# Second quantisation of a two-layer transformer kernel: the row maximum by a fold over four chunks, then two transposes instead of eight

## The chip, the cores and the metric

The kernel runs on one core of a Trainium2 chip. The metric is the device time of one execution in microseconds (us); lower is better. The core has TensorE (matrix products and transposes, results in PSUM), VectorE, ScalarE, GpSimd and the DMA queues of SyncE and ScalarE, all of them in order within themselves and tied together by semaphores that the kernel sets by hand.

## The reference

Two layers over a batch of 8 sequences of 256 tokens of width 128. Each layer is an attention part and a feed-forward part with residual sums. What the change touches is the feed-forward part of layer 0, whose second product takes a quantised input:

```python
def act_quant(x):
    scale = 127.0 / jnp.clip(jnp.max(jnp.abs(x), axis=-1, keepdims=True), 1e-05)
    return jnp.clip(jnp.round(x * scale), -128, 127) / scale

h = bit_linear(x, w1)                                # 128 -> 512
h = depthwise_conv1d(h.transpose(0, 2, 1), conv_w, conv_b)
h = jax.nn.silu(h.transpose(0, 2, 1))
return bit_linear(h, w2)                             # act_quant(h) @ quantised w2, 512 -> 128
```

The scale of a token is 127 over the largest magnitude of its 512 hidden values.

## The kernel before, in words

The host code only lays the inputs out. A pass of the loop handles three batches at once: stage 1 of batch t (layer 0 attention), stage 2 of batch t-1 (layer 0 FFN, layer 1 attention and experts) and the front of batch t+1 (norm, query and key projection, row scores). `iteration` on each engine writes the order out by hand. There are nine passes, t = 0 to 8; stage 2 runs in those of t = 1 to 8, stage 1 in those up to 7, the front in those up to 6. In the last pass stage 2 stands alone.

The hidden values of the FFN lie transposed: `hc` has 128 hidden channels on the partitions, and per partition 4 chunks (`HC`) of 256 tokens, so the 512 values of one token lie on 128 partitions in 4 chunks. The steps of stage 2 around the change are:

- VectorE `ffn_silu` (line 1201) finishes `hc` in two halves of two chunks each.
- TensorE `ffn_turn` (774) transposes the 8 blocks of 128x128 into the PSUM banks F[0] and F[1], one bank per 128 tokens. Tokens are now on the partitions.
- VectorE `ffn_quant2` reduces each bank to the largest magnitude (1207), clips it (1210), takes the reciprocal (1212) and makes `iv2` (1213) and the scale `s2` (1217).
- TensorE `ffn_scale` (781) turns and spreads `s2` back into F[0], ScalarE `ffn_out` (518) copies it to `q2b`, VectorE `ffn_round2` multiplies (1223) and rounds (1229) into `int2`.
- TensorE `ffn_down` (790) is the second product. VectorE `add2` (1238) adds the residual.

TensorE's order in a pass is: the input of the FFN, key scores 0 to 3 with pieces of `mix` between them, values 0, key scores 4 and 5, `ffn_turn`, values 1 (733), key scores 6 and 7 (711, 714), `ffn_scale`, values 2, `front` (656: the transposes of the next batch's normed input), half of values 3, `ffn_down`, the other half, `qk_proj` (670, 671) of the next batch, and then layer 1. The row scores of the next batch (686, 691) stand behind the first two expert groups. They wait for Q and K, whose rows SyncE's queue and ScalarE's copy from `parts` (266, 271, 478) once ScalarE and GpSimd have split the projection into three bf16 parts.

VectorE's order is: convolution, the statistics of the next batch's norm (`front`), `ffn_silu` twice, `front_apply` (1096, which waits for GpSimd's `l_rs`, line 387), `ffn_quant2`, `attn_out` half 0 (1137, 1141), `ffn_round2`, `add2`, and so on.

Of the kernel before, what the change touches and what calls it, by code (L numbers as in the profile page):

```python
# [17 lines left out]
ALU = mybir.AluOpType  # L18
ACT = mybir.ActivationFunctionType
AX = mybir.AxisListType  # L20

P = 128
B, S = 8, 256
T = S // P
# [11 lines left out]
HC = 4  # L36
# [24 lines left out]
         "st_ps": 8, "probs": 8, "pv_ps": NB, "rden": 2, "o_div": 2, "op_ps": 1, "x1": 1, "x1_kept": 1,  # L61
         "q1_max": 1, "q1_clip": 1, "q1_rec": 1, "q1_s": 1, "q1_inv": 1, "q1_big": 2, "q1_int": 1, "q1T_ps": 1, "q1b_ps": 1,
         "q1T_sb": 1, "q1b_sb": 1, "h_ps": 2, "h_sb": 2, "c_mid": HC, "c_left": HC, "c_all": HC, "th": 2, "silu": 2,
         "hT_ps": 2, "q2_max": 2, "q2_clip": 1, "q2_rec": 1, "q2_s": 1, "q2_inv": 1, "q2b_ps": 1, "q2b_sb": 1,
         "q2_big": T, "q2_int": T, "f_ps": T, "x2": T, "x2res": 1,
         "g_ps": 1, "g_sb": 1, "p_ps": 4, "p_sb": 4, "u_slot": 1, "m_ps": 1, "m_sb": 1,
         "x3T_ps": 1, "x3T_sb": 1, "a_ps": 1, "x3": T, "x4T_ps": 1, "x4T_sb": 1,
# [6 lines left out]
def layers_kernel(nc, a, out):  # L74
    ctx = ExitStack()
    with ctx:
        def sb(name, shape, dt=F32):
            return ctx.enter_context(nc.sbuf_tensor(name, shape, dt))
# [4 lines left out]
        sem = {n: ctx.enter_context(nc.semaphore(n)) for n in COUNT}  # L83
# [10 lines left out]
        def have(eng, name, b, k=None):  # L94

            n = COUNT[name]
            if isinstance(b, int):
                if b >= 0:
                    eng.wait_ge(sem[name], b * n + (n if k is None else k + 1))
            else:  # L100
                eng.wait_ge(sem[name], b * n + (n if k is None else k + 1))
# [62 lines left out]
        hc = sb("hc", [P, HC, S])  # L164
        th = sb("th_s", [P, HC, S])
        am2, cl2, rc2, s2, iv2 = (sb(n, [P, T]) for n in ("am2", "cl2", "rc2", "s2", "iv2"))
        q2b = sb("q2b", [P, S])
        int2 = sb("int2", [P, HC, S], BF16)
        x2 = sb("x2_s", [P, T, P])
        x2res = sb("x2res_s", [P, T, P])  # L170

# [283 lines left out]
        def _(act):  # L455
# [44 lines left out]
            def ffn_mid(b):  # L500
                for c in range(HC):
                    have(act, "h_sb", b, c // 2)
                    have(act, "hT_ps", b - 1)
                    have(act, "q2_big", b - 1)
                    nc.scalar.activation(hc[:, c, :], hs[:, c, 1:S + 1], ACT.Identity, bias=cb[:, c:c + 1],
                                         scale=cw[:, c, 1:2]).then_inc(sem["c_mid"], 1)
# [144 lines left out]
        def _(pe):  # L651
# [115 lines left out]
                    last.then_inc(sem["h_ps"], 1)  # L767

            def ffn_turn(b):
                have(pe, "silu", b)  # L770
                for t in range(T):
                    have(pe, "h_sb", b, t)
                    for c in range(HC):
                        last = pe.transpose(F[t][:, P * c:P * c + P], hc[:, c, P * t:P * t + P], ident[:, :])
                    last.then_inc(sem["hT_ps"], 1)

            def ffn_scale(b):
                have(pe, "q2_s", b)
                have(pe, "q2_max", b, 0)
                for t in range(T):  # L780
                    last = pe.matmul(F[0][:, P * t:P * t + P], s2[:, t:t + 1].broadcast_to([P, P]), ident[:, :],
                                     start=True, stop=True)
                last.then_inc(sem["q2b_ps"], 1)

            def ffn_down(b):
                have(pe, "q2_max", b)
                for t in range(T):
                    have(pe, "q2_int", b, t)
                    for c in range(HC):
                        last = pe.matmul(F[1][:, P * t:P * t + P], int2[:, c, P * t:P * t + P], w2q[:, P * c:P * c + P],  # L790
                                         start=(c == 0), stop=(c == HC - 1), skip_group_check=True)
                    last.then_inc(sem["f_ps"], 1)
# [283 lines left out]
        def _(dve):  # L1076
            v = nc.vector
# [119 lines left out]
            def ffn_silu(b, half):  # L1197

                cs = slice(2 * half, 2 * half + 2)
                have(dve, "th", b, half)  # L1200
                v.scalar_tensor_tensor(out=hc[:, cs, :], in0=th[:, cs, :], scalar=1.0, in1=hc[:, cs, :], op0=ALU.add,
                                       op1=ALU.mult).then_inc(sem["silu"], 1)

            def ffn_quant2(b):
                for t in range(T):
                    have(dve, "hT_ps", b, t)
                    v.tensor_reduce(am2[:, t:t + 1], F[t][:, :], AX.X, ALU.max, apply_absolute_value=True)\
                        .then_inc(sem["q2_max"], 1)
                have(dve, "q2_max", b)
                v.tensor_scalar(cl2[:, :], am2[:, :], 2 * Q_EPS, None, ALU.max).then_inc(sem["q2_clip"], 1)  # L1210
                have(dve, "q2_clip", b)
                v.reciprocal(rc2[:, :], cl2[:, :]).then_inc(sem["q2_rec"], 1)
                v.tensor_scalar(iv2[:, :], cl2[:, :], 0.5 / 127, wmean[:, 1:2], ALU.mult, ALU.mult)\
                    .then_inc(sem["q2_inv"], 1)
                have(dve, "q2_rec", b)
                have(dve, "q2b_ps", b - 1)
                v.tensor_scalar(s2[:, :], rc2[:, :], 127.0, None, ALU.mult).then_inc(sem["q2_s"], 1)

            def ffn_round2(b):
                have(dve, "q2b_sb", b)  # L1220
                for t in range(T):
                    cols = slice(P * t, P * t + P)
                    v.tensor_tensor(th[:, :, cols], hc[:, :, cols], q2b[:, None, cols].broadcast_to([P, HC, P]), ALU.mult)\
                        .then_inc(sem["q2_big"], 1)
                have(dve, "f_ps", b - 1)
                for t in range(T):
                    cols = slice(P * t, P * t + P)
                    have(dve, "q2_big", b, t)
                    v.tensor_scalar(int2[:, :, cols], th[:, :, cols], MAGIC, MAGIC, ALU.add, ALU.subtract)\
                        .then_inc(sem["q2_int"], 1)  # L1230
# [232 lines left out]
            def iteration(t, stage1=True, stage2=True, nxt=True, second=False):  # L1463
                if stage2:
                    ffn_take(t - 1)
                if second:
                    setup_rows()
                    dve.wait_ge(loaded["moe"], N_MOE)

                    step(v.tensor_scalar(gbh[:, :], gb[:, :], 0.5, None, ALU.add))  # L1470
                    dve.wait_ge(s_setv, setv[0])
                if stage2:
                    ffn_conv(t - 1, 0)
                    ffn_conv(t - 1, 1)
                    mix_in(t - 1)
                if nxt:
                    front(t + 1)
                if stage2:
                    ffn_silu(t - 1, 0)
                    ffn_silu(t - 1, 1)  # L1480
                if nxt:
                    front_apply(t + 1)
                if stage2:
                    ffn_quant2(t - 1)
                if stage1:
                    attn_out(t, 0)
                if stage2:
                    ffn_round2(t - 1)
                    add2(t - 1)
                    norm3(t - 1)  # L1490
                if stage1:
                    attn_out(t, 1)
                if stage2:
                    norm_apply("l3", x2, t - 1)
                    mix_out(t - 1)
                    attend(t - 1)
                if nxt:
                    values_in(t + 1)
                if stage1:
                    add1(t)  # L1500
                if stage2:
                    norm_apply("l4", x3, t - 1)
                if stage1:
                    ffn_norm(t)
                    norm_apply("l2", x1, t)
                if stage2:
                    route(t - 1, t + 1 if nxt else None, t if stage1 else None)
                    gate(t - 1, 3)
                    gate(t - 1, 4)
                    for c in (3, 4):  # L1510
                        gate_by_up(t - 1, c)
                        if nxt:
                            row_max(t + 1, c - 1)
                    for c in range(AHEAD, MC):
                        gate(t - 1, c)
                        if nxt:
                            row_max(t + 1, c - 1)
                        gate_by_up(t - 1, c)
                        if stage1 and c == AHEAD:
                            ffn_quant(t)  # L1520
                else:
                    ffn_max(t)
                    ffn_quant(t)
                    setup_sum_rows()
                    for k in range(8):
                        row_max(t + 1, k)
                if nxt:
                    max_parts(t + 1)
                if stage2:
                    finish(t - 1)  # L1530
# [70 lines left out]
```

## Time and profile before

| what | value |
|---|---|
| median of 3 runs | 493.51 us (493.16 to 496.73) |
| span of the profiled execution, first to last instruction | 489.1 us |
| TensorE matmul busy | 404.5 us, 83% |
| VectorE busy | 335.6 us, 69% |
| ScalarE busy | 175.2 us, 36% |
| GpSimd busy | 115.7 us, 24% |
| mean granted TensorE clock | 0.923 |

Busy shares are averages over stages with different limits. Which wait ends last in a stage is seen in the chain of waits and in the timelines. In those, a row shows the start, the duration (of all the instructions merged into it), the engine and line, what is written and read, and in brackets the idle time of the engine just before and what ended it. Matmuls overlap, so the distance from one start to the next is what a group of them costs the engine, not its duration.

### The profile page before, as it was taken

Reading aid. Unit: us, or ns where it says so; the run is one execution under the profiler, and the core shown is the slowest. Engines: PE = TensorE matmul, PEld = TensorE weight load, DVE = VectorE, ACT = ScalarE, POOL = GpSimd, SP = SyncE. Lnnn points to the kernel's source line nnn. Section 1 sums busy time; section 2 is a strip of 40 time slices with the busy share of each in tenths; the row PEclk is TensorE's granted clock in tenths of the full one; section 3 lists DMA queues with packets and bytes.
Section 4 is the critical chain, followed back from the end, with each engine's and each line's share of the span. In section 5 each row is a group of like instructions: output and inputs, shape, how many; then the busy total and the mean of one; then the engine's idle time right before and its main releaser. Section 6 shows DMA issues by size and latency. Waiting matters only on the chain.

```text
span 489.1 us, 14112 instructions
## 1 busy us (share of the span) xinstructions
PE 404.5 (83%) x5356; PEld 295.6 (60%) x5356; DVE 335.6 (69%) x1122; ACT 175.2 (36%) x378; POOL 115.7 (24%) x182
## 2 busy tenths in 40 slices
PE   3277978996999699969998799959995999875567
PEld 2245724774787368736875487727873677564446
DVE  4844366777787678775887578757876686677454
ACT  1211430542454235432545146414542353333023
POOL 4600030131413231231215041504131310130104
PEclk9999997899999889997999799969998899989579
DMA  4640075015001500070005200340015000000000
GB/s 136 181 137 3 3 97 157 6 26 76 1 14 24 77 2 12 7 83 7 12 0 68 28 8 5 44 52 0 12 22 53 0 13 3 2 1 12 0 1 13
DMA packets 25251, 17.09 MB, mean 35 GB/s; under 512 B 2945, under 2 KB 23937, under 8 KB 25217
## 3 DMA queue, kind: packets, MB, share of 16 engines
q1 hardware_dynamic: 22176, 12.96, 15.6%
q10 hardware_dynamic: 3040, 3.67, 3.6%
q8 instruction: 22, 0.36, 0.3%
q14 instruction: 13, 0.10, 0.1%
HBM read 9.02 MB, written 1.05 MB: 21 GB/s over the span
## 4 chain that ended last, share of the span: by engine, by line
PE 50%; issue 14%; DMA 11%; DVE 10%; SPq 9%; ACT 2%; POOL 2%; DVEq 0%; POOLq 0%; ACTq 0%
DMA K<-parts_s 10%; PE F L891 6%; PE A L714 4%; PE M L859 4%; PE A L691 4%; PE A L711 3%; SPq L266 3%; SPq L271 3%; PE M L818 3%; PE O L733 3%; PE F L859 3%; PE A L686 3%; PE M L860 3%; PE F L860 2%; SPq L295 2%
## 5 line engine op out<-in xcount | busy, mean ns | idle before, releaser
L416 POOL TENSOR_TENSOR inter<-inter,cbs 128x256 f32<-128x256 f32 x64 | 44.8, 726 | 132.9 <-ACT cbs L560 119.2
L384 POOL TENSOR_TENSOR l_ve_s<-l_mv_s,eps 128x2 f32<-128x2 f32 x32 | 8.3, 259 | 209.5 <-DVE l_mv_s L1091 209.5
L686 PE MATMUL A<-mask_s,identb 128*128 128x384 bf16 x64 | 25.9, 404 | 32.2 <-DMA K<-parts_s 29.1
L486 ACT ACTIVATE PT<-A 128x512 f32<-128x512 f32 x64 | 37.3, 594 | 35.4 <-PE A L714 34.7
L1121 DVE TENSOR_REDUCE mx<-A 128x4 f32<-128x384 f32 x64 | 35.5, 555 | 19.6 <-PE A L691 19.2
L891 PE MATMUL F<-md_s,inter 128*128 128x128 f32 x288 | 42.9, 283 | 1.1 <-POOL inter L416 1.0
L891 PEld LDWEIGHTS F<-md_s,inter 128*128 128x128 f32 x288 | 37.5, 191 | 5.8 <-POOL inter L416 3.7
L818 PE MATMUL M<-PG,AT 128*128 128x128 f32 x256 | 37.0, 292 | 0.0
L859 PE MATMUL M<-x4T,mg_s 128*128 128x256 f32 x96 | 36.0, 461 | 0.4 <-DVE inter L1342 0.4
L1096 DVE TENSOR_SCALAR l_xn_s<-x_s,l_mv_s,l_rs_s 128x128 f32<-128x128 f32 x64 | 25.1, 432 | 16.1 <-POOL l_rs_s L387 16.0
L818 PEld LDWEIGHTS M<-PG,AT 128*128 128x128 f32 x256 | 33.6, 205 | 0.5
L552 ACT ACTIVATE gth<-M 128x256 f32<-128x256 f32 x48 | 18.4, 383 | 42.2 <-PE M L860 42.2
L809 PE MATMUL F<-BV,G 128*128 128x512 f32 x64 | 31.5, 596 | 1.1 <-ACT PG L528 0.6
L860 PE MATMUL M<-x4T,mu_s 128*128 128x256 f32 x96 | 31.8, 416 | 0.0
L686 PEld LDWEIGHTS A<-mask_s,identb 128*128 128x128 bf16 x64 | 6.9, 108 | 38.9 <-issue 29.6
L691 PEld LDWEIGHTS A<-K,Q 48*32 48x32 bf16 x1024 | 15.2, 103 | 23.1 <-issue 23.1
L552 ACT ACTIVATE gth<-F 128x256 f32<-128x256 f32 x24 | 9.3, 386 | 53.4 <-PE F L860 52.9
L1336 DVE SCALAR_TENSOR_TENSOR ga<-gth,M 128x256 f32<-128x256 f32 x48 | 19.9, 417 | 12.2 <-ACT gth L552 12.0
L714 PEld LDWEIGHTS A<-Q,K 50*128 50x128 bf16 x512 | 18.3, 95 | 15.6 <-issue 15.6
L691 PE MATMUL A<-K,Q 48*32 48x96 bf16 x1024 | 26.3, 231 | 0.0
L711 PE MATMUL A<-mask_t,identb 128*128 128x512 bf16 x64 | 24.8, 388 | 1.6 <-DMA Q<-nhl 1.6
L528 ACT ACTIVATE PG<-F 128x512 f32<-128x512 f32 x32 | 19.0, 597 | 19.4 <-PE F L809 19.4
(230 smaller groups left out, 890.2 us busy)
## 6 DMA issues: line engine op xcount, KB each, us to landing
Q<-parts_s SPq DMA_DIRECT2D x40, 64.0 KB
K<-parts_s SPq DMA_DIRECT2D x40, 64.0 KB
x_s<-in_x SPq DMA_DIRECT2D x8, 128.0 KB, 6.1
ctxT_s<-in_ctxT SPq DMA_DIRECT2D x8, 128.0 KB, 5.8
ctx_all<-in_ctxT SPq DMA_DIRECT2D x1, 1024.0 KB, 8.0
ctxn<-in_ctx SPq DMA_DIRECT2D x8, 128.0 KB, 5.7
out<-y SPq DMA_DIRECT2D x8, 128.0 KB, 1.9
mg_s<-in_mg SPq DMA_DIRECT2D x1, 576.0 KB, 7.2
```

Of the source, the lines that this page charges most:

```text
L416: pool.tensor_tensor(inter[:, c, :], inter[:, c, :], cbs[:, c % 4, :], ALU.mult)\
L486: nc.scalar.activation(PT[:, n % 2, 8 * (k % 2):8 * (k % 2) + 8, :].rearrange("p h q -> p (h q)"), A[k % 2][:, :], ACT.Exp).then_inc(sem[" ...
L686: pe.matmul(bank[:, 0:HG * KT], identb[:, :], mask_s[:, t:t + 1, :].broadcast_to([P, HG, KT]), start=True, stop=False, skip_group_check=True)
L691: tile = pe.matmul(bank[QT * j:QT * j + QT, KT * h:KT * h + KT], Q[0:ROWS, HG * hg + h, q0:q0 + QT], K[0:ROWS, HG * hg + h, q0:q0 + KT], s ...
L711: pe.matmul(bank[:, :], identb[:, :], mask_t[:, min(n, 1):min(n, 1) + 1, :].broadcast_to([P, 8, WIN]), start=True, stop=False, skip_group_ ...
L714: last = pe.matmul(bank[:, WIN * h:WIN * h + WIN], K[:, 8 * half + h, WIN * n:WIN * n + KEYS], Q[:, 8 * half + h, WIN * n:WIN * n + WIN], ...
L809: pe.matmul(F[1 - k % 2][:, :], G[:, :], BV[:, 4 * k:4 * k + 4, :], start=True, stop=True)\
L818: pe.matmul(MB[0][:, 0:P], AT[:, h, :], PG[:, h, :], start=(h == 0), stop=False)
L859: pe.matmul(bank[:, 0:S], mg[:, c, :], x4T[:, :], start=True, stop=True)
L860: pe.matmul(bank[:, S:2 * S], mu[:, c, :], x4T[:, :], start=True, stop=True)\
L891: last = pe.matmul(Y[:, P * t:P * t + P], inter[:, c, P * t:P * t + P], md[:, c, :], start=(c == 0 and t == 0), stop=(c == MC - 1), skip_g ...
L1121: v.tensor_reduce(mx[:, HG * hg:HG * hg + HG, t], A[(k + 1) % 2][:, 0:HG * KT] .rearrange("p (h c) -> p h c", c=KT), AX.X, ALU.max).then_i ...
```

## The change

Ahead of the transposes VectorE folds the four chunks: a new step `ffn_widest` writes `hm`, 128 x 256, the largest magnitude over the chunks of `hc` for each partition and token. It reads `hc` with the chunk as the innermost index, so that one element and the next lie 256 floats apart. It stands behind the second `ffn_silu` and ahead of `front_apply` in VectorE's order. `ffn_turn` waits for `hm` and transposes its two blocks into F[0] alone. `ffn_quant2` takes the maximum over both blocks with one reduce of 128 x 256 to 128 x 2, without the magnitude. The semaphores' counts follow, and some waits go or move. The diff:

```diff
--- before.py
+++ after.py
@@ -61,7 +61,7 @@
          "st_ps": 8, "probs": 8, "pv_ps": NB, "rden": 2, "o_div": 2, "op_ps": 1, "x1": 1, "x1_kept": 1,
          "q1_max": 1, "q1_clip": 1, "q1_rec": 1, "q1_s": 1, "q1_inv": 1, "q1_big": 2, "q1_int": 1, "q1T_ps": 1, "q1b_ps": 1,
          "q1T_sb": 1, "q1b_sb": 1, "h_ps": 2, "h_sb": 2, "c_mid": HC, "c_left": HC, "c_all": HC, "th": 2, "silu": 2,
-         "hT_ps": 2, "q2_max": 2, "q2_clip": 1, "q2_rec": 1, "q2_s": 1, "q2_inv": 1, "q2b_ps": 1, "q2b_sb": 1,
+         "hm": 1, "hT_ps": 1, "q2_max": 1, "q2_clip": 1, "q2_rec": 1, "q2_s": 1, "q2_inv": 1, "q2b_ps": 1, "q2b_sb": 1,
          "q2_big": T, "q2_int": T, "f_ps": T, "x2": T, "x2res": 1,
          "g_ps": 1, "g_sb": 1, "p_ps": 4, "p_sb": 4, "u_slot": 1, "m_ps": 1, "m_sb": 1,
          "x3T_ps": 1, "x3T_sb": 1, "a_ps": 1, "x3": T, "x4T_ps": 1, "x4T_sb": 1,
@@ -166,6 +166,7 @@
         am2, cl2, rc2, s2, iv2 = (sb(n, [P, T]) for n in ("am2", "cl2", "rc2", "s2", "iv2"))
         q2b = sb("q2b", [P, S])
         int2 = sb("int2", [P, HC, S], BF16)
+        hm = sb("hm", [P, S])
         x2 = sb("x2_s", [P, T, P])
         x2res = sb("x2res_s", [P, T, P])
 
@@ -500,7 +501,6 @@
             def ffn_mid(b):
                 for c in range(HC):
                     have(act, "h_sb", b, c // 2)
-                    have(act, "hT_ps", b - 1)
                     have(act, "q2_big", b - 1)
                     nc.scalar.activation(hc[:, c, :], hs[:, c, 1:S + 1], ACT.Identity, bias=cb[:, c:c + 1],
                                          scale=cw[:, c, 1:2]).then_inc(sem["c_mid"], 1)
@@ -767,23 +767,21 @@
                     last.then_inc(sem["h_ps"], 1)
 
             def ffn_turn(b):
-                have(pe, "silu", b)
-                for t in range(T):
-                    have(pe, "h_sb", b, t)
-                    for c in range(HC):
-                        last = pe.transpose(F[t][:, P * c:P * c + P], hc[:, c, P * t:P * t + P], ident[:, :])
-                    last.then_inc(sem["hT_ps"], 1)
+                have(pe, "hm", b)
+                have(pe, "h_sb", b)
+                for t in range(T):
+                    last = pe.transpose(F[0][:, P * t:P * t + P], hm[:, P * t:P * t + P], ident[:, :])
+                last.then_inc(sem["hT_ps"], 1)
 
             def ffn_scale(b):
                 have(pe, "q2_s", b)
-                have(pe, "q2_max", b, 0)
+                have(pe, "q2_max", b)
                 for t in range(T):
                     last = pe.matmul(F[0][:, P * t:P * t + P], s2[:, t:t + 1].broadcast_to([P, P]), ident[:, :],
                                      start=True, stop=True)
                 last.then_inc(sem["q2b_ps"], 1)
 
             def ffn_down(b):
-                have(pe, "q2_max", b)
                 for t in range(T):
                     have(pe, "q2_int", b, t)
                     for c in range(HC):
@@ -1201,11 +1199,17 @@
                 v.scalar_tensor_tensor(out=hc[:, cs, :], in0=th[:, cs, :], scalar=1.0, in1=hc[:, cs, :], op0=ALU.add,
                                        op1=ALU.mult).then_inc(sem["silu"], 1)
 
+            def ffn_widest(b):
+
+                have(dve, "silu", b)
+                have(dve, "hT_ps", b - 1)
+                v.tensor_reduce(hm[:, :], hc[:, :, :].rearrange("p c s -> p s c"), AX.X, ALU.max,
+                                apply_absolute_value=True).then_inc(sem["hm"], 1)
+
             def ffn_quant2(b):
-                for t in range(T):
-                    have(dve, "hT_ps", b, t)
-                    v.tensor_reduce(am2[:, t:t + 1], F[t][:, :], AX.X, ALU.max, apply_absolute_value=True)\
-                        .then_inc(sem["q2_max"], 1)
+                have(dve, "hT_ps", b)
+                v.tensor_reduce(am2[:, :], F[0][:, 0:S].rearrange("p (t c) -> p t c", t=T), AX.X, ALU.max)\
+                    .then_inc(sem["q2_max"], 1)
                 have(dve, "q2_max", b)
                 v.tensor_scalar(cl2[:, :], am2[:, :], 2 * Q_EPS, None, ALU.max).then_inc(sem["q2_clip"], 1)
                 have(dve, "q2_clip", b)
@@ -1218,6 +1222,7 @@
 
             def ffn_round2(b):
                 have(dve, "q2b_sb", b)
+                have(dve, "hm", b)
                 for t in range(T):
                     cols = slice(P * t, P * t + P)
                     v.tensor_tensor(th[:, :, cols], hc[:, :, cols], q2b[:, None, cols].broadcast_to([P, HC, P]), ALU.mult)\
@@ -1478,6 +1483,7 @@
                 if stage2:
                     ffn_silu(t - 1, 0)
                     ffn_silu(t - 1, 1)
+                    ffn_widest(t - 1)
                 if nxt:
                     front_apply(t + 1)
                 if stage2:
```

## Rows read from the trace of the kernel before

**Rows 1.** Chain of waits in order of time, steady pass: start us, us, what.
```profile
252.18 0.39 ACT q2b L518
254.37 0.64 PE F L790 x8
263.48 8.65 DMA K<-parts_s
```

**Rows 2.** Timeline of TensorE, the same pass: start us, us, engine line op.
```profile
248.06 1.09 PE L774 MATMUL F<-ident,hc 128*128 128x128 f32 x8
249.09 0.65 PE L733 MATMUL O<-PT,V 128*32 128x64 f32 x32
...
251.43 0.71 PE L781 MATMUL F<-ident,s 128*128 128x128 f32 x4
...
253.11 0.44 PE L656 MATMUL A<-ident,l_xn_s 128*128 128x128 f32 x2
253.47 0.65 PE L733 MATMUL M<-PT,V 128*32 128x64 f32 x32
...
272.25 0.50 PE L686 MATMUL A<-mask_s,identb 128*128 128x384 bf16 x1 [5.19 <-DMA K<-parts_s]
```

**Rows 3.** Line 774: its instructions; idle time before them (us, times), by releaser.
```profile
L774 PE MATMUL F<-ident,hc x64: 272/273/330, 95.9 to 451.0; 128*128 128x128 f32 x64
...
  DVE hc L1201: 7.9, 2
```

**Rows 4.** Timeline of VectorE, the same pass as in rows 2.
```profile
246.24 1.43 DVE L1201 SCALAR_TENSOR_TENSOR hc<-th_s,hc 128x512 f32<-128x512 f32 x2
248.26 0.60 DVE L1096 TENSOR_SCALAR l_xn_s<-x_s,l_mv_s,l_rs_s 128x128 f32<-128x128 f32 x2 [0.59 <-POOL l_rs_s L387]
248.78 1.28 DVE L1207 TENSOR_REDUCE am<-F 128x1 f32<-128x512 f32 x2
250.09 0.17 DVE L1210 TENSOR_SCALAR cl<-am 128x2 f32<-128x2 f32 x1
...
250.50 0.17 DVE L1217 TENSOR_SCALAR s<-rc 128x2 f32<-128x2 f32 x1
...
252.60 1.29 DVE L1223 TENSOR_TENSOR th_s<-hc,q2b 128x512 f32<-128x512 f32 x2 [0.70 <-ACT q2b L518]
```

**Rows 5.** Groups by line, VectorE's reduces: busy us, mean ns of one | idle before.
```profile
L1207 DVE TENSOR_REDUCE am<-F 128x1 f32<-128x512 f32 x16 | 10.3, 684 | 1.8 <-PE F L774 1.8
...
L1156 DVE TENSOR_REDUCE am<-l_xn_s 128x2 f32<-128x256 f32 x8 | 3.2, 403 | 0.0
...
L1440 DVE TENSOR_REDUCE csum<-ctx_all 128x8 f32<-128x2048 f32 x1 | 2.3, 2286 | 0.0
...
L1393 DVE TENSOR_REDUCE qsum<-Wq_s 128x8 f32<-128x1024 f32 x1 | 1.2, 1220 | 0.0
```

**Rows 6.** Lines 1438 and 1307: shortest/median/longest ns, first and last start.
```profile
L1438 DVE COPY bkd<-columns_s x2: 167/170/172, 39.9 to 40.1; 64x8 f32<-64x8 f32 x2
...
L1307 DVE COPY repe<-etop x8: 160/161/171, 118.1 to 473.7; 128x8 f32<-128x8 f32 x8
```

**Rows 7.** Timelines of VectorE and TensorE, last pass.
```profile
448.77 1.34 DVE L1201 SCALAR_TENSOR_TENSOR hc<-th_s,hc 128x512 f32<-128x512 f32 x2
450.17 1.11 PE L774 MATMUL F<-ident,hc 128*128 128x128 f32 x8 [3.86 <-DVE hc L1201]
450.86 1.29 DVE L1207 TENSOR_REDUCE am<-F 128x1 f32<-128x512 f32 x2 [0.75 <-PE F L774]
```

**Rows 8.** Timeline of TensorE, pass seven, ahead of the key scores.
```profile
400.05 0.39 PE L711 MATMUL A<-mask_t,identb 128*128 128x512 bf16 x1 [0.99 <-DMA Q<-nhl]
```

**Rows 9.** Stretches: us, busy us of each engine, granted clock, DMA share, GB/s.
```profile
272.00:277.00 5.00, 4.75 (x41) 2.96 (x42) 2.07 (x9) 0.38 (x1) 0.00 (x0) 0.50 0.05 13
...
400.00:408.00 8.00, 7.95 (x198) 5.91 (x198) 5.16 (x11) 5.07 (x9) 0.00 (x0) 1.00 0.01 2
```

## Prediction, written before the changed kernel was run

> **What bounds the kernel now.** I read the chain of waits in order of time first, then TensorE's timeline, then VectorE's, all over one steady pass of the loop (about 240 to 292 us), and then the last pass, where no attention work covers the FFN. The chain runs from ffn_scale through ScalarE's copy of q2b (L518) and VectorE's rounding to ffn_down (L790), from there to the projection of the next batch's queries and keys, and then into the row copies that land with K at about 272.1 [rows 1]. TensorE stands idle for 5.19 us before row_scores because of those copies [rows 2]. They start a fixed distance behind qk_proj, which stands behind ffn_down in TensorE's order. So whatever delays ffn_turn, ffn_scale or ffn_down by 1 us delays the copies, row_scores and the pass by 1 us: the 5.19 us are no cushion, they move along.
>
> The reader should see two things around ffn_turn. First, TensorE reaches it at 248.06 [rows 2], and the second SiLU half has ended at 246.24 + 1.43 = 247.67 [rows 4]. In seven of eight passes the turn waits for nothing; its only waits for hc, one of the weight load and one of the matmul, lie in the last pass [rows 3]. The spare time is 0.39 us. Second, the work after the turn is paced by TensorE and not by VectorE: s2 is ready at 250.50 + 0.17 = 250.67, but ffn_scale starts at 251.43, when two key score groups are through [rows 2, 4]. So the two PSUM reduces of ffn_quant2 (L1207) are off the chain by 0.76 us: making them shorter buys nothing in a steady pass.
>
> **What is removed.** Six of eight transposes. Eight take 249.09 - 248.06 = 1.03 us from start to the next tile's start; two (L656) take 253.47 - 253.11 = 0.36 [rows 2]. TensorE gives back 0.67 us, on the chain. The two reduces from PSUM, 684 ns each, become one of 256 elements from PSUM; the nearest row is L1156, 403 ns [rows 5]. That is hidden. The dropped waits (hT_ps on ScalarE, q2_max on TensorE's ffn_down) end long before they are asked for, and cost nothing now.
>
> **What is added.** One VectorE reduce, ffn_widest, over all 1024 columns of hc, 256 results, each from four elements that lie 256 floats apart. It stands between the SiLU and front_apply in VectorE's order, and the turn must wait for it. Call its duration C. The trace has no such read, so I bound it. From below: TENSOR_REDUCE takes 1220 ns for 1024 elements and 2286 for 2048, both contiguous in SBUF [rows 5], which is 1.04 ns per element and 0.15 us fixed. Nothing in these rows gives a reduce more than one element per 1.04 ns, so 1.22 us is the lower end. From above: each element as dear as two, 2.29 us by the row of 2048. The nearest thing to a hop in the trace is a write: L1438 puts 8 elements 18 floats apart in 170 ns, against 161 for 8 in short runs (L1307) [rows 6]. 9 ns on 8 elements is about one more slot per element, which points to the upper end, but it is a write and the difference is near the noise of so short an operation. I take the middle, C = 1.75 us.
>
> The Trainium skill bears on this and speaks against the change. "Vector Engine (DVE) Microarchitecture Reference", Measured stream behaviour on trn2, says that a port keeps its full rate only for runs of two or more adjacent 4-byte words, and gives 1.73 ns per column where one source hops with every element. An estimate by that page is 1024 x 1.73 = 1.77, with the 0.15 us above 1.92 us, and the sum would be +7.6 us. The same section reports a one-source operation that alternated between two regions and kept the full rate, by which C would be the 1.22 of the rows. No run shown so far decides between them.
>
> **The sum for a steady pass.** ffn_widest starts at 247.67 + 0.03 = 247.70 (the gap as from the reduces' end, 248.78 + 1.28 = 250.06, to L1210 at 250.09 [rows 4]). It ends at 247.70 + C. TensorE starts a matmul 0.06 us behind a VectorE result (last pass: SiLU end 450.11, turn 450.17 [rows 7]). The two transposes then hold it 0.36 us: the next tile starts at 247.70 + C + 0.06 + 0.36 = 248.12 + C, where before it started at 249.09. The pass grows by d = C - 0.97. With C = 1.75 that is +0.78 us, of which the pause ahead of the turn is 1.45 and the transposes give back 0.67.
>
> Does another engine get in the way? Queued behind ffn_widest on VectorE are front_apply, ffn_quant2, attn_out and ffn_round2. front_apply now waits 0.59 us for GpSimd's l_rs, until 248.26 [rows 4]; that wait is swallowed. It then runs from 247.70 + C for 0.52 us (start to next start, 248.26 to 248.78), the small reduce takes 0.40 and the path from its end to s2 takes 250.67 - 250.06 = 0.61. s2 is ready at 249.23 + C. ffn_scale starts at 251.43 + C - 0.97 = 250.46 + C. So 1.2 us of cover is left whatever C is. If that cover were gone, each further us on VectorE would cost one. TensorE's front(t+1) asks for l1_xn only at 253.11 [rows 2]. ScalarE's exps and q2b follow TensorE, and GpSimd has nothing that waits for the moved work but l_rs's reader.
>
> **The last pass.** There the turn, the reduces and the rest are in series. Before: from SiLU end 450.11 to reduces' end 450.86 + 1.29 = 452.15 [rows 7]. After: 450.11 + 0.03 + C + 0.06 + 0.44 (two transposes to their end, L656 [rows 2]) + 0.03 + 0.40 = 451.07 + C. The difference is C - 1.08.
>
> **Total.** L1207 runs 16 times, two per pass [rows 5], so there are eight passes: 7 x (C - 0.97) + (C - 1.08) = 8C - 7.87. C = 1.22 gives +1.9, 1.75 gives +6.1, 2.29 gives +10.5. The profiled execution has a span of 489.1 us; the median of the runs is 493.51, so 4.4 us lie around the span, which the change does not touch. Forecast: span 495.2, time 493.5 + 6.1 = 499.6, 1.2% slower.
>
> **Rivals.**
> (a) The strided read costs nothing. C = 1.22, +1.9, 495.4 us. For it: every contiguous reduce of the trace, whatever its source, sits on the same line of 1.04 ns per element, so the engine and not the memory sets the pace. Against it: none of these rows has an isolated element. Chance 0.30.
> (b) Each element costs two slots or a little more. C about 2.29, +10.5, 504.0 us. For it: L1438 against L1307 [rows 6]. Chance 0.17.
> (c) Not slower: the four-way fold of SBUF data runs two elements at a time. C = 0.15 + 0.53 = 0.69, -2.3, 491.2 us. The decisive point is C = 0.98; below it the six transposes weigh more than the pause. Against it: the two contiguous SBUF reduces [rows 5] show no such rate. Chance 0.03.
> (d) The new pause lowers TensorE's clock. After the 5.19 us pause the stretch 272 to 277 shows a granted clock of 0.50, the lower of its two levels (1.2 and 2.4 GHz) [rows 2, 9]; after a pause of 0.99 us in pass seven the clock stays at 1.00 [rows 8, 9]. A pause of 1.45 lies much nearer the second. If it did fall for a like stretch, 4.75 us busy at half pace would be some 2.4 us more per pass, 7 x 2.4 + 6.1 = +23, 516 us. Chance 0.03.
> (e) A VectorE delay that I missed eats the 1.2 us of cover. It would have to add more than that to each pass, and would land among (b). Chance 0.02.
>
> **How the numbers follow.** The forecast, C from 1.5 to 2.05, has 0.45, and by itself spans 497.6 to 502.0 us (8C - 7.87 = +4.1 to +8.5). The range must also take in (a), and most of (b): 494.8 to 504.8. A measurement of this kernel tells about 1% from no change. 1% is 4.9 us, which is reached at C = 1.60. (a), (c) and the low edge of the forecast are within 1%: 0.30 + 0.03 + 0.03 = 0.36. Faster by over 1% needs C below 0.37, where (c) does not reach: 0.01. The rest is slower: 0.63.
>
> **What would show each step.** The tile hm's reduce should have a mean of 1.75 us (1.22 in rival a, 2.29 in b). L774's successor should show 16 transposes and an idle time of C - 0.30 per pass ahead of them with the new reduce as its releaser. ffn_scale should still find s2 ready, the wait for l_rs should be gone, and row_scores should still wait 5.2 us for K in the steady passes, later by d. The granted clock from 248 to 258 should stay at 1.00. The prediction is wrong if C lies below 1.5, if the 5.2 us wait shrinks by as much as the turn is late, or if ffn_scale waits for s2.

## The result and the profile after

| | before | after |
|---|---|---|
| median | 493.34 us (491.19 to 496.73, 4 runs) | 509.62 us (506.72 to 513.5, 4 runs) |
| ratio | | 1.0334, 95% interval 1.0272 to 1.0396 |
| span of the profiled execution | 489.1 us | 508.3 us |
| mean granted clock | 0.923 | 0.882 |

The changed kernel is 3.3% slower, 16.3 us by the medians. The forecast was 499.6 us with a range up to 504.8. The ratios here and below leave out executions more than 1.5% above the fastest of their kernel (two of the four of e2_fill among them), so a ratio can differ from the quotient of two medians, and the rows shown of e1, e2 and e8 come from executions so left out (500.67, 510.24 and 513.61 us). The mean granted clock is that of the profiled execution and does not measure the loss: other executions of the kernel before had 0.879 at 494.28 and 496.56 us.

VectorE's new reduces, grouped by line (the columns of rows 5):

```profile
L1206 DVE TENSOR_REDUCE hm<-hc 128x256 f32<-128x1024 f32 x8 | 15.2, 1902 | 0.3
L1211 DVE TENSOR_REDUCE am<-F 128x2 f32<-128x256 f32 x8 | 3.4, 424 | 2.4 <-PE F L773 2.2
```

The fold takes 1.90 us. VectorE's timeline in a steady pass, which answers to rows 4:

```profile
257.31 1.42 DVE L1199 SCALAR_TENSOR_TENSOR hc<-th_s,hc 128x512 f32<-128x512 f32 x2
258.76 1.91 DVE L1206 TENSOR_REDUCE hm<-hc 128x256 f32<-128x1024 f32 x1
260.59 0.59 DVE L1094 TENSOR_SCALAR l_xn_s<-x_s,l_mv_s,l_rs_s 128x128 f32<-128x128 f32 x2
261.27 0.42 DVE L1211 TENSOR_REDUCE am<-F 128x2 f32<-128x256 f32 x1
...
262.13 0.17 DVE L1221 TENSOR_SCALAR s<-rc 128x2 f32<-128x2 f32 x1
...
266.15 1.29 DVE L1228 TENSOR_TENSOR th_s<-hc,q2b 128x512 f32<-128x512 f32 x2 [1.70 <-ACT q2b L518]
```

And TensorE's in the same pass, which answers to rows 2:

```profile
260.80 0.43 PE L773 MATMUL F<-ident,hm 128*128 128x128 f32 x2 [1.60 <-DVE hm L1206]
261.17 1.08 PE L733 MATMUL O<-PT,V 128*32 128x64 f32 x32
262.02 1.08 PE L733 MATMUL O<-PT,denom 128*32 128x64 f32 x32
263.03 0.61 PE L711 MATMUL A<-mask_t,identb 128*128 128x512 bf16 x1
...
264.98 0.71 PE L780 MATMUL F<-ident,s 128*128 128x128 f32 x4
```

TensorE pauses for 1.60 us ahead of the turn, and then the same 64 matmuls of values 1 that took 0.65 and 0.63 us before take 1.08 and 1.08. From the first of them to ffn_scale it is 264.98 - 261.17 = 3.81 us; before it was 251.43 - 249.09 = 2.34 [rows 2]. That is 1.47 us which no term of the sum holds. The stretches behind the turn, one per pass, with the same columns as rows 9, say what it is:

```profile
98.70:102.10 3.40, 3.35 (x88) 2.42 (x89) 2.71 (x9) 1.13 (x2) 0.00 (x0) 1.00 0.02 5
150.90:154.30 3.40, 3.40 (x79) 2.10 (x80) 2.59 (x9) 0.48 (x1) 0.00 (x0) 0.65 0.02 5
206.10:209.50 3.40, 3.40 (x76) 2.52 (x76) 2.38 (x9) 0.00 (x0) 0.00 (x0) 0.57 0.00 0
260.80:264.20 3.40, 3.40 (x76) 2.54 (x76) 2.34 (x9) 0.00 (x0) 0.00 (x0) 0.55 0.00 0
315.90:319.30 3.40, 3.37 (x75) 2.44 (x75) 2.12 (x8) 0.00 (x0) 0.00 (x0) 0.52 0.00 0
370.60:374.00 3.40, 3.36 (x75) 2.42 (x75) 2.12 (x8) 0.00 (x0) 0.00 (x0) 0.53 0.00 0
424.80:428.20 3.40, 3.34 (x75) 2.42 (x75) 1.78 (x7) 0.00 (x0) 0.00 (x0) 0.53 0.02 5
```

In six of seven passes the granted clock falls right behind the pause; at 0.52 to 0.65 over these 3.40 us, most of the stretch lies at the lower of the two levels (1.2 and 2.4 GHz). In the kernel before, the stretch at the same place (248.00 to 251.50) has 1.00. The prediction's formula gives 8 x 1.90 - 7.87 = +7.3 us for the delay of the turn. The loss behind the pause can be read pass by pass: the distance from the turn's start to ffn_scale's start is 2.71 us in the pass where the clock stayed up and 3.82 to 4.18 us in the other six, 8.2 us more in all, and in the pass of 150.90 the low stretch went on behind ffn_scale and took 1.4 us more. Together that is 7.3 + 9.7 = 17.0 us, near the 16.3 of the medians and short of the 19.2 by which the two profiled spans differ. Of the rest, 2.3 us are longer waits for K, before and after:

```profile
L686 PE MATMUL A<-mask_s,identb 128*128 128x384 bf16 x64 | 25.9, 404 | 32.2 <-DMA K<-parts_s 29.1
L686 PE MATMUL A<-mask_s,identb 128*128 128x384 bf16 x64 | 24.8, 388 | 35.4 <-DMA K<-parts_s 31.4
```

The eight other executions have 29.9 to 32.0 us here, whatever their order on TensorE, so nothing ties this part to the change.

### The profile page after: what moved, and what is told of

It reads as the page before. It is cut to its first block, busy times and chain, and to the rows that moved or that the text cites. A ratio compares the mean times of both kernels' runs of the same rounds, so it can differ in the third digit from the quotient of the medians.

```text
span 508.3 us, 14023 instructions
## 1 busy us (share of the span) xinstructions
PE 406.7 (80%) x5308; PEld 294.8 (58%) x5308; DVE 344.2 (68%) x1122; ACT 175.0 (34%) x378; POOL 115.6 (23%) x182
## 3 DMA queue, kind: packets, MB, share of 16 engines
HBM read 9.02 MB, written 1.05 MB: 20 GB/s over the span
## 4 chain that ended last, share of the span: by engine, by line
PE 47%; issue 15%; DVE 12%; DMA 11%; SPq 9%; ACT 3%; POOL 2%; DVEq 0%; POOLq 0%; ACTq 0%
DMA K<-parts_s 10%; PE F L889 6%; PE M L857 4%; PE A L691 4%; SPq L267 3%; PE M L816 3%; PE A L714 3%; PE A L711 3%; SPq L272 3%; PE F L857 3%; PE M L858 3%; PE A L686 3%; PE O L733 2%; DVE hm L1206 2%; PE F L858 2%
## 5 line engine op out<-in xcount | busy, mean ns | idle before, releaser
L686 PE MATMUL A<-mask_s,identb 128*128 128x384 bf16 x64 | 24.8, 388 | 35.4 <-DMA K<-parts_s 31.4
L1094 DVE TENSOR_SCALAR l_xn_s<-x_s,l_mv_s,l_rs_s 128x128 f32<-128x128 f32 x64 | 25.0, 430 | 12.5 <-POOL l_rs_s L388 12.4
L711 PE MATMUL A<-mask_t,identb 128*128 128x512 bf16 x64 | 27.5, 429 | 4.8 <-DMA Q<-nhl 4.8
L714 PEld LDWEIGHTS A<-Q,K 50*128 50x128 bf16 x512 | 19.6, 98 | 18.3 <-issue 18.3
L714 PE MATMUL A<-Q,K 50*128 50x64 bf16 x512 | 27.4, 197 | 0.0
L528 ACT ACTIVATE PG<-F 128x512 f32<-128x512 f32 x32 | 19.0, 597 | 19.4 <-PE F L807 19.4
```

The costliest lines, as they stand in the source:

```text
L686: pe.matmul(bank[:, 0:HG * KT], identb[:, :], mask_s[:, t:t + 1, :].broadcast_to([P, HG, KT]), start=True, stop=False, skip_group_check=True)
L711: pe.matmul(bank[:, :], identb[:, :], mask_t[:, min(n, 1):min(n, 1) + 1, :].broadcast_to([P, 8, WIN]), start=True, stop=False, skip_group_ ...
L714: last = pe.matmul(bank[:, WIN * h:WIN * h + WIN], K[:, 8 * half + h, WIN * n:WIN * n + KEYS], Q[:, 8 * half + h, WIN * n:WIN * n + WIN], ...
```

## The experiments

Two things had to be told apart: how much of the loss is the late turn and how much the clock, and what makes the fold long. My theory: the loss is 7.3 us of delay plus about 9 us of clock, the clock falls because TensorE stands idle, and the fold is long because each element it reads lies alone. Rivals: a reduce with 256 results is slow in itself; the loss beyond the delay comes from the queues behind the turn.

**e1_adjacent: the fold over adjacent floats.** The same work in shape, but neighbours are read.

```diff
-v.tensor_reduce(hm[:, :], hc[:, :, :].rearrange("p c s -> p s c"), AX.X, ALU.max,
+v.tensor_reduce(hm[:, :], hc[:, :, :].rearrange("p c (a k) -> p (c a) k", k=HC), AX.X, ALU.max,
...
```

> The changed kernel, but the fold reduces four adjacent floats instead of four that lie 256 floats apart (the scales then come from the wrong tokens; the work has the same shape). Theory (the stride makes the fold 0.68 us longer, and only the long pause of TensorE lowers its clock): fold 1.22 us, pause ahead of the turn 0.9 us, granted clock stays at 1.00 until ffn_down, time 8 x 1.22 - 7.87 = +1.9 over before, about 495. Rival A (any pause at that place lowers the clock): fold 1.22 us, but the clock still falls in most passes, about 495 + 7 x 1.7 = 507. Rival B (a reduce with 256 results is slow in itself, whatever the stride): fold 1.9 us and about 509, as the changed kernel.

Measured: ratio 1.0019 (0.9974 to 1.0065), where the theory's +1.9 us is 1.004. The grouped line of the fold, TensorE's timeline and the stretch behind that turn:

```profile
L1206 DVE TENSOR_REDUCE hm<-hc 128x256 f32<-128x1024 f32 x8 | 9.8, 1220 | 0.3
...
256.56 0.43 PE L773 MATMUL F<-ident,hm 128*128 128x128 f32 x2 [0.92 <-DVE hm L1206]
...
256.50:259.90 3.40, 3.34 (x88) 2.42 (x88) 2.65 (x9) 1.10 (x2) 0.00 (x0) 1.00 0.00 0
```

So 0.68 us of the fold are the stride's and the 256 results cost nothing. A pause of 0.92 us left the clock at 1.00 in all seven passes. Rivals A and B fall. Taking 0.68 us off the fold takes three percent off the time, far more than 8 x 0.68 = 5.4 us: the clock stays up as well.

**e2_fill: TensorE busy during the fold.** The strided fold stays, and the turn still waits for it.

```diff
+FILL = 12
...
+                have(pe, "h_sb", b)
+                have(pe, "silu", b)
+                for _ in range(FILL):
+                    pe.transpose(F[1][:, 0:P], ident[:, :], ident[:, :])
                 have(pe, "hm", b)
-                have(pe, "h_sb", b)
```

> The changed kernel with 12 transposes of the identity into the unused F[1] ahead of the wait for hm, so that TensorE works while VectorE folds; the turn is as late as before them. Theory (the clock's fall is a loss of its own, caused by the idle time): clock 1.00 from the turn to ffn_down in the steady passes, the turn's delay of 0.93 us stays, time 8 x 1.90 - 7.87 = +7.3 over before, about 501. Rival (the loss beyond the delay is not the clock's but that of queues behind the turn, ScalarE's exps or VectorE's order): the clock is irrelevant and the time stays near 509.

Measured: ratio 1.0142 (1.0086 to 1.0199), +7.0 us on 493.3, where the formula gives +7.3. The timeline of a steady pass, and the stretch behind its turn:

```profile
262.50 1.53 PE L774 MATMUL F<-ident 128*128 128x128 f32 x12
264.14 0.44 PE L777 MATMUL F<-ident,hm 128*128 128x128 f32 x2
264.51 0.65 PE L734 MATMUL O<-PT,V 128*32 128x64 f32 x32
...
266.86 0.71 PE L784 MATMUL F<-ident,s 128*128 128x128 f32 x4
...
264.10:267.50 3.40, 3.35 (x88) 2.42 (x89) 2.71 (x9) 1.11 (x2) 0.00 (x0) 1.00 0.00 0
```

With useless work in the pause the clock stays at 1.00 behind the turn in passes two to seven (in the first it was low before the turn was reached), and values 1 is back at 0.65 us. The interval lies wholly below that of the changed kernel. The distance between the two ratios, 1.0334 - 1.0142 = 0.019 or 9.5 us, is what the fall of the clock costs; the rest is the delay. By itself this is a rough figure: each ratio carries about 0.006 either way, and that of e2 rests on two executions, 499.8 and 502.92 us.

The rows give the same division without the ratios. From the turn's start to ffn_scale's start it is 266.86 - 264.14 = 2.72 us. Over the seven passes this distance sums to 19.3 us, against 27.2 in the changed kernel, and from ffn_scale to the wait for K it is another 1.4 us shorter: 9.4 us. That this execution as a whole is no faster than the changed kernel's (510.24 against 510.02 us) comes from two other places. In the first pass the clock was already low from about 94 us on, the 12 transposes took 2.82 us there, and the turn starts 4.6 us later. And from the waits for K to the next turn, six passes sum to 4.9 us more, with the clock at the lower level for 44 us there against 35. In the executions shown of the other kernels that stretch is low for 31 (e7) to 45 us (e8), so it varies without the added transposes too; that they play no part in it is not shown.

**e8_long_adjacent and e9_mid_adjacent: the pause without the stride.** The adjacent fold of e1 with one more adjacent reduce of 512 or 192 elements ahead of it.

```diff
+v.tensor_reduce(hm[:, 0:128], hc[:, :, :].rearrange("p c s -> p (c s)")[:, 0:512]
+                .rearrange("p (a k) -> p a k", k=HC), AX.X, ALU.max,
+                apply_absolute_value=True).then_inc(sem["hm"], 1)
+have(dve, "hm", b, 0)
...
```

> The fold over four adjacent floats (1.22 us, values of the wrong tokens) with one more adjacent reduce of 512 ahead of it, so that both take 1.9 us as the strided fold does. Theory (only the length of the pause counts for the clock): pause 1.6 us, clock at 0.50 for a stretch behind the turn in most passes as in the changed kernel, ratio 1.033. Rival (the strided read itself disturbs something): ratio about 1.015, clock 1.00 behind the turn.

> As the last, with 192 elements in the additional reduce, together 1.6 us: pause about 1.27 us, between 0.92 (clock stays) and 1.60 (clock falls). Theory without the clock: 8 x 1.59 - 7.87 = +4.9, ratio 1.010. With the clock's fall in most passes some 9 us more, ratio 1.028. The theory has no forecast which of the two; in some passes it may fall and in others not.

Measured: e8 1.0305 (1.0214 to 1.0395), e9 1.0294 (1.0194 to 1.0393), near the 1.033 of the theory and the 1.028 that it had for falls in most passes. The strided read is gone and the loss is back, so what counts is the time that TensorE waits, and not what VectorE reads meanwhile. In e8, with a pause of 1.56 us, the clock is down behind the turn in five of seven passes. e9's turns and the stretches behind them, three of the seven passes:

```profile
148.81 0.59 PE L773 MATMUL F<-ident,hm 128*128 128x128 f32 x2 [1.23 <-DVE hm L1210]
205.67 0.44 PE L773 MATMUL F<-ident,hm 128*128 128x128 f32 x2 [1.23 <-DVE hm L1210]
258.07 0.63 PE L773 MATMUL F<-ident,hm 128*128 128x128 f32 x2 [1.23 <-DVE hm L1210]
...
148.80:152.20 3.40, 3.39 (x75) 2.44 (x75) 2.29 (x8) 0.00 (x0) 0.00 (x0) 0.52 0.02 5
205.60:209.00 3.40, 3.33 (x88) 2.42 (x88) 2.74 (x10) 1.09 (x2) 0.00 (x0) 1.00 0.00 0
258.00:261.40 3.40, 3.33 (x74) 2.40 (x75) 2.25 (x9) 0.00 (x0) 0.00 (x0) 0.53 0.00 0
```

A pause of 1.23 us lowers the clock in four of seven passes of this execution and leaves it alone in three. So the length of a pause does not decide alone. What lay ahead of it was not the same in these passes: where the clock held, it had come back to 1.00 from its last low stretch 7.8, 19.2 and 21.1 us before the turn (at 90.9, 186.5 and 401.5 us), and where it fell, 23.3 to 23.8 us before. The changed kernel fits this (4.9 us in the pass that held, 22.9 to 24.1 in the six others), but in e8 it also fell behind a turn 19.4 us after its return, so what decides stays open. In these traces the risk begins between a pause of 0.92 and one of 1.23 us.

**e6_reads: what a lonely element costs.** A series of VectorE operations behind the last pass, each twice. The core of the edit, with the line numbers added:

```diff
+one(v.tensor_reduce(hm[:, :], hc[:, :, :].rearrange("p c (a k) -> p (c a) k", k=4), AX.X, ALU.max))       # 1549
+one(v.tensor_reduce(q2b[:, :], hc[:, :, :].rearrange("p c s -> p s c"), AX.X, ALU.max))                   # 1550
...
+one(v.tensor_reduce(oT[:, 0:P], hc[:, :, :].rearrange("p c (s j) -> p s c j", j=2), AX.XY, ALU.max))      # 1552
+one(v.tensor_reduce(rden[:, 0:8], th[:, :, :].rearrange("p c (k a) -> p c a k", a=2), AX.X, ALU.max))     # 1553
...
+one(v.tensor_reduce(xnT[:, :], hc[:, 0:4:2, :].rearrange("p c s -> p s c"), AX.X, ALU.max))               # 1555
...
```

> The changed kernel with a series of VectorE operations behind the last pass, twice each, that measure reads by their order alone. Theory (an element that lies alone costs more than one with a neighbour): reduce of 1024 in adjacent fours 1.22 us; fours 256 floats apart 1.9; fours 64 floats apart 1.9 or more; pairs of neighbours that then hop 256 floats 1.22; step of 2 floats between 1.22 and 2.5; 512 elements hopping between two chunks 512 floats apart 0.7 if only two regions alternate, 1.0 if each hop costs; TENSOR_SCALAR of 1024 in order about 0.6, with the chunk innermost 1.9 or more. Rival (the many results cost, not the hops): adjacent fours 1.9 as well. The time of the kernel says nothing here, it is longer by the series.

Measured, grouped by line (1551 reads fours that lie 64 floats apart, 1557 and 1558 are a TENSOR_SCALAR in order and with the chunk innermost):

```profile
L1551 DVE TENSOR_REDUCE x3T<-th_s 128x256 f32<-128x1024 f32 x2 | 3.8, 1884 | 0.1
L1550 DVE TENSOR_REDUCE q2b<-hc 128x256 f32<-128x1024 f32 x2 | 3.8, 1884 | 0.1
L1553 DVE TENSOR_REDUCE rden_s<-th_s 128x8 f32<-128x1024 f32 x2 | 2.4, 1220 | 0.1
L1552 DVE TENSOR_REDUCE oT<-hc 128x128 f32<-128x1024 f32 x2 | 2.4, 1220 | 0.1
L1549 DVE TENSOR_REDUCE hm<-hc 128x256 f32<-128x1024 f32 x2 | 2.4, 1215 | 0.0
L1558 DVE TENSOR_SCALAR inter<-th_s 128x1024 f32<-128x1024 f32 x2 | 2.3, 1136 | 0.1
L1557 DVE TENSOR_SCALAR inter<-th_s 128x1024 f32<-128x1024 f32 x2 | 1.4, 694 | 0.1
...
L1555 DVE TENSOR_REDUCE xnT<-hc 128x256 f32<-128x512 f32 x2 | 1.4, 692 | 0.1
L1554 DVE TENSOR_REDUCE x4T<-hc 128x256 f32<-128x512 f32 x2 | 1.4, 686 | 0.1
```

A walk over four regions costs 1884 ns for 1024 elements, whether they are 64 or 256 floats apart; less the fixed 0.15 us that is 1.69 ns each. Pairs of neighbours that then hop, and a step of two floats, cost nothing more (1220). And an element-by-element change between only two chunks costs next to nothing: 692 ns for 512, against 686 for neighbours. The theory's forecast for fours and for pairs held, and the step of two floats came out at the lower end of its bounds; for the two regions both outcomes had been left open. For TENSOR_SCALAR the theory missed: 1.9 us or more with the chunk innermost was expected, and it took 1.14.

**e4_late and e10_late_again: the strided fold, with work beside it.** TensorE's order is changed and nothing else.

```diff
-                    ffn_turn(t - 1)
...
                     values(t, 1)
                     key_scores(t, 6)
...
+                    ffn_turn(t - 1)
...
                     key_scores(t, 7)
+                    values(t, 2, 0, 1)
...
                     ffn_scale(t - 1)
...
-                    values(t, 2)
+                    values(t, 2, 1, 2)
...
```

> The changed kernel with another order on TensorE: values 1 and key scores 6 go ahead of ffn_turn, key scores 7 and half of values 2 between ffn_turn and ffn_scale. Theory (the turn's place is what makes the fold dear): the fold of 1.90 us is covered by 1.7 us of TensorE work, no pause over 0.3 us ahead of the turn or the scale, ffn_scale starts 0.1 us earlier than before the change relative to the second SiLU half, clock 1.00; steady passes -0.1 each, last pass +0.8, time 492 to 495. Rival A (the pause moves ahead of ffn_scale, since fold, turn, small reduce and scalars are one chain of 3.5 us): 0.5 to 1 us of idle there, 497 to 500. Rival B (the clock falls there too): above 503.

> The kernel with the strided fold and the late turn once more, in more rounds, beside the pairs. Theory: ratio 0.996 to 1.000, since the steady passes gain 0.15 us and the last pass loses 0.8. Rival: the place saves more than that and the ratio stays at 0.9978 or lower with an interval below 1.

Measured: e4 0.9978 (0.9937 to 1.0018), e10 1.0025 (0.9986 to 1.0064): the time of the kernel before, with the fold still at 1.97 and 1.96 us. e10 lies above the 0.996 to 1.000 that was expected, though its interval reaches into it; the small gain is not shown. TensorE in a steady pass of e4:

```profile
251.94 0.43 PE L773 MATMUL F<-ident,hm 128*128 128x128 f32 x2
252.21 0.38 PE L711 MATMUL A<-mask_t,identb 128*128 128x512 bf16 x1
...
253.50 0.71 PE L780 MATMUL F<-ident,s 128*128 128x128 f32 x4
```

No idle time is named ahead of the turn or the scale in the steady passes. So the loss of 3.3% belongs to the place of the turn in TensorE's order; the fold as such costs nothing once 1.7 us of other matmuls lie beside it.

**e7_pairs: what the runs point to.** One reduce folds the chunks in two pairs, which is a read between two regions; four blocks are turned, behind values 1.

```diff
-v.tensor_reduce(hm[:, :], hc[:, :, :].rearrange("p c s -> p s c"), AX.X, ALU.max,
+v.tensor_reduce(th[:, 0:2, :], hc[:, :, :].rearrange("p (g c) s -> p g s c", c=2), AX.X, ALU.max,
...
+    for g in range(2):
+        last = pe.transpose(F[0][:, P * (2 * t + g):P * (2 * t + g) + P], th[:, g, P * t:P * t + P],
+                            ident[:, :])
```

> The fold takes the chunks in two pairs (512 results, each from two floats that lie 256 apart, 1024 read), TensorE turns four blocks instead of two into F[0], one reduce of 512 in PSUM follows; and the turn stands behind values 1. Theory (a read that alternates between two regions is at full rate, the turn is covered by values 1): fold 1.22 us, no pause ahead of the turn, ffn_scale 0.4 us earlier than in the kernel before, steady passes -0.4, last pass +0.7: -2.1 us, ratio about 0.996. Rival A (only 512 reads between two chunks are fast, the four-chunk walk is slow): fold 1.9, ratio 1.00. Rival B (K's rows or VectorE set the pass, not ffn_scale): fold 1.22, but ratio 1.000 or above.

Measured: ratio 0.9932 (0.9881 to 0.9984), 0.7% faster than the kernel before and 4% faster than the changed one. Its fold, and TensorE in a steady pass:

```profile
L1209 DVE TENSOR_REDUCE th_s<-hc 128x512 f32<-128x1024 f32 x8 | 10.0, 1246 | 0.3
...
249.02 0.66 PE L774 MATMUL F<-ident,th_s 128*128 128x128 f32 x4
...
251.07 0.71 PE L782 MATMUL F<-ident,s 128*128 128x128 f32 x4 [0.18 <-DVE s L1224]
```

The fold is at full rate and the turn is not waited for. ffn_scale now waits 0.18 us for s2, so in this stage VectorE's chain is the next limit. The theory's 0.996 lies inside the interval. e7 changes the fold and the order together; it lies below e10 (1.0025), which has the four-way fold and the turn still later, but no run here has the pairs with the early turn.

## Why the prediction was wrong

- **Which way and by which mechanism:** the late turn sits on the chain and is not absorbed by the wait for K. This held. The six waits for K at row_scores did not shrink: 31.4 us in all after, 29.1 before.
- **The fold's duration C:** taken as 1.75 us, measured 1.90. The estimate from the Trainium skill ("Vector Engine (DVE) Microarchitecture Reference", Measured stream behaviour on trn2) was 1.92, and this trace agrees with 1.69 ns per element beside the page's 1.73. The other case of that section, full rate between two regions, shows as well (692 ns for 512), but it does not carry over to four. The rule that the prediction quotes from that section, a full rate only for two or more adjacent words, did not hold for every lone float here: the step of two floats took 1220 ns for 1024, the full rate. L1438 against L1307 pointed to 2.29 and overstated it. This term was mis-sized by 0.15 us, 1.2 us in all, and 1.90 lies inside the forecast's 1.5 to 2.05.
- **The delay d = C - 0.97:** the pause was 1.60 us, as C - 0.30 gives, and two transposes took 0.37 us to the next start. e2, where only the delay is left, measured +7.0 us against 7.3, within an interval of 4.2 to 9.8 us.
- **VectorE's cover:** s2 was ready at 262.30 and ffn_scale began at 264.98, 2.68 us later, of which 1.47 are the slower clock's; the remaining 1.2 is the cover of the sum. It held, and so did the swallowed wait for l_rs: L1094 shows no idle time at 260.59.
- **The step that failed:** "A pause of 1.45 lies much nearer the second", in rival (d), by which the clock was to stay at 1.00 and was given 0.03. It had one row behind it, the pause of 0.99 us in pass seven [rows 8], and another of 5.19, and I interpolated between them. e9 shows that 1.23 us is enough in four of seven passes. It cost 9.5 us of the 16.5 by the ratios of e2, 9.7 us by the rows. The price that I put on it, 2.4 us per pass, was too high: it took a low stretch of 4.75 us from another place, and here it was shorter. An estimate from the row of 260.80: 3.40 us at a granted clock of 0.55 leave 3.40 x 0.45 = 1.5 us of work undone, and the matmuls behind the turn lost 1.47. So the expected clock of 1.00 from 248 to 258 is the statement that the runs refute.
- **The range:** it was built from C alone. With C = 1.90 and the measured loss behind the pause the same sum gives 493.3 + 7.3 + 9.7 = 510.3; measured 509.62. That is a sum made afterwards, and its closeness is no merit of the prediction.
- **The time around the span:** the 4.4 us that the prediction set between span and median are no fixed cost. In the runs listed above an execution's time exceeds its span by 1.7 us (510.02 against 508.3); the profiled execution before was simply quicker than the median, some 490.8 us by the same 1.7. The forecast does not depend on it.

## What to carry to other kernels

When a change puts a new producer ahead of a matmul, count the pause that it opens on TensorE, and price it twice: once as delay, and once as a stretch at the lower clock if it exceeds what the trace has shown to be harmless. Put independent matmuls between the producer's start and its consumer; the order on TensorE decided 3% here, and behind other matmuls the fold's 1.9 us cost nothing measurable. On VectorE, fold in pairs: in these runs a reduce that alternates between two regions, or reads neighbours before it hops, kept the full rate (692 and 1220 ns for 512 and 1024 floats), and one that walks over four did not (1884).

## What the runs showed of the hardware that I had not expected

- TensorE's clock fell behind pauses of 1.23 to 1.60 us in a stretch that is otherwise busy (in 4, 5 and 6 of 7 passes), and in none of 7 behind 0.84 to 0.92 us. The same pause of 1.23 us did and did not lower it within one execution.
- Useless transposes in the pause raised the granted clock behind it from about 0.55 to 1.00, and took 9.4 us off the stretches behind the turn.
- An isolated float costs 1.69 ns in a walk over four regions and 1.05 ns between two, (692 - 154) / 512.
- TENSOR_SCALAR on 1024 floats took 694 ns in order and 1136 with the chunk innermost, 442 ns more; the reduce over 1024 floats lost 664 ns by the same walk (1220 to 1884).
